# A hybrid block on one core: first attention inputs and masks made ready during the projection, first copies ahead of a root, semaphores raised a stage ahead

## The edit

A new object, `UnitStart`, owns the first unit's queries and keys, the bf16 identity and the two masks, all allocated before the projection. SyncE loads the queries of block 0 of unit 0 after the stores of the projection's block 4 and the keys after those of block 5; GpSimd makes the masks and VectorE the bf16 identity during the projection. In the projection ScalarE's first root moves behind its first three copies. The semaphores of projection and attention are allocated, and raised by GpSimd, before the first expert layer, those of the output stage and the second expert layer before the projection. To make room, `prob[0]` and the two `ao` tiles of the attention lie in `row_slots`, which now lives to the end.

```diff
+class UnitStart:
+    BLOCKS = 1
...
+    def load_queries(self, eng, c):
+        for r, (part, _) in enumerate(PAIRS):
+            src = self.qk_dram[0, part, 0:GD, c * BLK:(c + 1) * BLK].rearrange("(h d) t -> d h t", d=DK)
+            eng.dma_start(self.q0[r * DK:(r + 1) * DK, :, c * BLK:(c + 1) * BLK], src).then_inc(self.first_loaded[c], 16)
...
+    def load_keys(self, eng, c):
...
+    def make_masks(self, pool):
...
 def attention_project(nc, sem, ahead, unit, x_dram, qk_dram, v_dram, ident):
...
                         sp.dma_start(dst, parts[name][u][:, :, h, :]).then_inc(stored[u], 16)
+                if m == per:
+
+                    for i in range(2):
+                        sp.wait_ge(stored[i], ONE + STORES * per // 2)
+                    unit.load_queries(sp, 0)
+                if m == per + 1:
+                    unit.load_keys(sp, 0)
...
+        @block.gpsimd
+        def _(pool):
+            unit.make_masks(pool)
...
-            root(EARLY)
             copy_xt(0)
             copy_xt(1)
             copy_compressed(0)
+            root(EARLY)
...
             statistics(EARLY)
+            nc.vector.tensor_copy(unit.identb[:], ident[:]).then_inc(unit.made, 1)
...
 def attention_units(...)
-        prob = [sb(f"prob{i}", [P, HG, BLK]) for i in range(2)]
+        prob = [row_slots[:, 0:8, :].rearrange("p a d -> p (a d)").rearrange("p (h t) -> p h t", h=HG), sb("prob1", [P, HG, BLK])]
...
-        ao = [sb(f"ao{i}", [P, STEP, GD]) for i in range(2)]
+        ao = [row_slots[:, 8 + i, :].rearrange("p (t c) -> p t c", t=STEP) for i in range(2)]
...
         @block.gpsimd
         def _(pool):
-            nc.gpsimd.memset(mask_rows[:], 0.0).then_inc(s["mask_zero"], 1)
...
             for i in range(SLOTS):
-                if i == 0:
-                    pool.wait_ge(s["made"], ONE + 3)
...
-            first_queries(0)
-            first_queries(1)
+            unit.load_queries(sp, 1)
...
-            for c in range(QB):
-                first_keys_of(c)
+            for c in range(unit.BLOCKS, QB):
+                unit.load_keys(act, c)
...
-            nc.vector.tensor_copy(identb[:], ident[:]).then_inc(s["made"], 1)
...
 def hybrid_block(nc, a, out):
...
+            attention_semaphores = StageSemaphores(nc, LATER_OF_PROJECT + LATER_OF_ATTENTION)
             product_key_memory(nc, f1_sem, "f1_", ...)
-        with StageSemaphores(nc, LATER_OF_ATTENTION) as sem:
-            attention_project(nc, sem, ahead, x2, qk, v, ident)
-            shared.close()
-            attention_units(nc, sem, ...)
-        with StageSemaphores(nc, ["f2_" + name for name in LATER_OF_EXPERTS]) as sem:
+        with attention_semaphores as sem:
+            f2_semaphores = StageSemaphores(nc, ["f2_" + name for name in LATER_OF_NORM + LATER_OF_EXPERTS] + LATER_OF_OUTPUT)
+            with ExitStack() as unit_ctx:
+                unit = UnitStart(nc, sem, unit_ctx, qk)
+                attention_project(nc, sem, ahead, unit, x2, qk, v, ident)
+                attention_units(nc, sem, unit, row_slots, ...)
+        with f2_semaphores as sem:
```

More of the change, by code:

```diff
@@ L1502, in piece_columns, with __init__, sb, attention_project @@
     return min(BLK, (qt + 1) * P - kb * BLK)
-def attention_project(nc, sem, ahead, x_dram, qk_dram, v_dram, ident):
+class UnitStart:
+    BLOCKS = 1
+    def __init__(self, nc, sem, ctx, qk_dram):
+        def sb(name, shape, dt=BF16):
+            return ctx.enter_context(nc.sbuf_tensor("at_" + name, shape, dt))
+        self.nc, self.qk_dram = nc, qk_dram
+        self.q0, self.k0 = sb("q0", [P, HG, SEQ]), sb("k0", [P, HG, SEQ])
+        self.identb, self.mask_rows, self.mask_cols = (sb(n, [P, P]) for n in ("identb", "mask_rows", "mask_cols"))
+        self.first_loaded = [sem(f"at_first_loaded{i}") for i in range(QB)]
+        self.mask_zero, self.made = sem("at_mask_zero"), sem("at_made")
+    def load_queries(self, eng, c):
[3 more added lines that the diff above has]
+    def load_keys(self, eng, c):
+        for i in range(len(PAIRS)):
+            r = (i + len(PAIRS) // 2) % len(PAIRS)
+            src = self.qk_dram[1, PAIRS[r][1], 0:GD, c * BLK:(c + 1) * BLK].rearrange("(h d) t -> d h t", d=DK)
+            eng.dma_start(self.k0[r * DK:(r + 1) * DK, :, c * BLK:(c + 1) * BLK], src).then_inc(self.first_loaded[c], 16)
+    def make_masks(self, pool):
+        nc = self.nc
+        nc.gpsimd.memset(self.mask_rows[:], 0.0).then_inc(self.mask_zero, 1)
+        nc.gpsimd.memset(self.mask_cols[:], 0.0).then_inc(self.mask_zero, 1)
+        pool.wait_ge(self.mask_zero, ONE + 2)
+        nc.gpsimd.affine_select(out=self.mask_rows[:], in_=self.mask_rows[:], compare_op=ALU.is_ge, fill=NEG, base=0,
+                                pattern=[[-1, P]], channel_multiplier=1).then_inc(self.made, 1)
+        nc.gpsimd.affine_select(out=self.mask_cols[:], in_=self.mask_cols[:], compare_op=ALU.is_ge, fill=NEG, base=0,
+                                pattern=[[1, P]], channel_multiplier=-1).then_inc(self.made, 1)
+def attention_project(nc, sem, ahead, unit, x_dram, qk_dram, v_dram, ident):
     with ExitStack() as ctx:
@@ L1760, in attention_plan, with attention_units @@
     return steps, turns, starts, ends, prologue
-def attention_units(nc, sem, out_t, qk_dram, v_dram, ao_dram, ident):
+def attention_units(nc, sem, unit, row_slots, out_t, qk_dram, v_dram, ao_dram, ident):
     steps, turns, starts, ends, prologue = attention_plan()
@@ L1772, in pb @@
             return ctx.enter_context(nc.psum_tensor("at_" + name, shape, F32))
[L1774 to L1777, removed]
+        identb, mask_rows, mask_cols = unit.identb, unit.mask_rows, unit.mask_cols
+        q = [unit.q0] + [sb(f"q{i}", [P, HG, SEQ], BF16) for i in range(1, SLOTS)]
+        k = [unit.k0] + [sb(f"k{i}", [P, HG, SEQ], BF16) for i in range(1, SLOTS)]
         v = [sb(f"v{i}", [P, QT, HG, VC]) for i in range(SLOTS)]
-        prob = [sb(f"prob{i}", [P, HG, BLK]) for i in range(2)]
+        prob = [row_slots[:, 0:8, :].rearrange("p a d -> p (a d)").rearrange("p (h t) -> p h t", h=HG), sb("prob1", [P, HG, BLK])]
         part_max, row_max = [sb(f"part_max{i}", [P, ROWS, QB]) for i in range(QB)], sb("row_max", [P, P])
@@ L1787, in attention_units @@
         p_ring = [pb(f"p_ring{i}", [P, BLK]) for i in range(RING)]
-        names = ("made", "mask_zero", "turn_ready", "turn_taken", "row_max_ready", "m_steps", "m_ready",
+        names = ("turn_ready", "turn_taken", "row_max_ready", "m_steps", "m_ready",
                  "m_loaded", "s_ready", "prob_ready", "pv_done", "out_copied", "ao_steps", "ao_ready", "ones_set", "floor_set", "p_o_zero",
@@ L1791, in attention_units @@
         s = {n: sem("at_" + n) for n in names}
+        s["made"] = unit.made
         loaded = [sem(f"at_loaded{i}") for i in range(SLOTS)]
         v_loaded = sem("at_v_loaded")
-        first_loaded = [sem(f"at_first_loaded{i}") for i in range(QB)]
+        first_loaded = unit.first_loaded
         stored = [sem(f"at_stored{i}") for i in range(2)]
@@ L1828, in _ @@
         def _(sp):
[L1829 to L1833, removed]
             def load(n, i):
@@ L1858, in store @@
                 sp.dma_start(ao_dram[first:first + BLK, g * GD:(g + 1) * GD].rearrange("(t p) c -> p t c", p=P),
-                             ao[b % 2][:]).then_inc(stored[b % 2], 16)
-            first_queries(0)
-            first_queries(1)
+                             ao[b % 2]).then_inc(stored[b % 2], 16)
+            unit.load_queries(sp, 1)
             for turn in prologue:
@@ L1866, in _ @@
             sp.dma_start(v[0][:].rearrange("p t h c -> p (t h c)"), v_dram[0, :, :]).then_inc(v_loaded, 16)
-            first_queries(2)
-            first_queries(3)
+            for c in range(2, QB):
+                unit.load_queries(sp, c)
             for g in range(NST):
@@ L1984, in _ @@
         def _(act):
[L1985 to L1990, removed]
             def copy_out(b):
@@ L2057, in normalise @@
                 dve.wait_ge(s["ao_steps"], ONE + b + 1)
-                nc.vector.tensor_tensor(ao[b % 2][:].rearrange("p t (h c) -> p t h c", h=HG), bank[:, :, :, 0:DK],
+                nc.vector.tensor_tensor(ao[b % 2].rearrange("p t (h c) -> p t h c", h=HG), bank[:, :, :, 0:DK],
                                         recip[:].unsqueeze(3).to_broadcast([P, STEP, HG, DK]), ALU.mult).then_inc(s["turn_taken"], 1)
@@ L2209 @@
 """.split()
+LATER_OF_PROJECT = """
+ap_v_ones ap_var_ready ap_root_ready ap_xln_ready ap_xt_ready ap_xt_copied ap_c_ready ap_c_copied ap_q_ready
+ap_k_ready ap_v_ready ap_first_q ap_first_k ap_rest_q ap_rest_k ap_second_q ap_second_k ap_third_q
+ap_third_k ap_v_copied ap_ln_steps ap_x_loaded0 ap_x_loaded1 ap_x_loaded2 ap_stored0 ap_stored1
+""".split()
+LATER_OF_OUTPUT = """
+ao_wo_loaded ao_turned ao_copied ao_summed ao_rows_loaded0 ao_rows_loaded1 ao_rows_loaded2 ao_x_loaded0
+ao_x_loaded1
+""".split()
 LATER_OF_ATTENTION = """
@@ L2271, in hybrid_block @@
```

(13 more changed lines are left out.)

## The program it belongs to

```python
x = x + memory(layernorm(x))        # neural memory: gradients, then a read
x = x + experts(layernorm(x))       # product-key memory, 4096 experts, top 8, 8 heads
x = x + attention(layernorm(x))     # below
x = x + experts(layernorm(x))

def attention(x):                   # 16 heads of 16, batch 2, 2048 rows
    c_q = x @ W_dq                  # 256 -> 64
    Q = (c_q @ W_uq).reshape(B, S, 16, 16)
    c_kv = x @ W_dkv
    K = (c_kv @ W_uk).reshape(B, S, 16, 16)
    V = (c_kv @ W_uv).reshape(B, S, 16, 16)
    scores = einsum('bqhd,bkhd->bhqk', Q, K) / sqrt(16)
    scores = where(causal, scores, -inf)
    out = einsum('bhqk,bkhd->bqhd', softmax(scores), V)
    return out.reshape(B, S, 256) @ W_o
```

## Baseline

| what | value |
|---|---|
| median of 3 runs | 3468.83 us (3467.43 to 3470.23) |
| the profiled execution, its own time | 3470.43 us |
| its span | 3468.6 us |
| busy: TensorE, VectorE, ScalarE, GpSimd | 92%, 85%, 47%, 20% |
| projection, first transpose to the loads of the attention | 1331.95 to 1420.15 us |
| attention, first loads to the issue of the last store | 1420.15 to 2374.39 us |
| row-score matmuls (line 1898): mean over the attention, mean up to 1460 us | 362 ns, 494 ns |

### One profiled run, no edit

One profiled execution on the slowest core, in us unless ns is written; L12 is line 12 of the kernel. 1 busy time (PEld: TensorE's weight loads), 2 busy tenths in 40 slices (PEclk: granted clock), 3 DMA queues, 4 the chain that ended last, 5 costly groups with the idle time before them and its releaser, 6 DMA issues. The chain is left out here.

```text
span 3468.6 us, 74962 instructions
## 1 busy us (share of the span) xinstructions
PE 3182.9 (92%) x29442; PEld 2231.3 (64%) x29442; DVE 2959.0 (85%) x9044; ACT 1623.6 (47%) x2224; POOL 676.5 (20%) x353
## 2 busy tenths in 40 slices
PE   8998799999999987789999999997789999999997
PEld 7886587878788776333333333334567878787876
DVE  5757899999999995788888888874799999999996
ACT  4534444444444434346666656664344444444431
POOL 0000233333333340200000000000033333333333
PEclk9999999999999998799999999999899999999999
DMA  4224000000000004651112121004200000000000
GB/s 155 77 70 146 7 14 20 11 11 20 11 20 11 17 8 151 163 76 33 34 35 50 33 38 31 8 6 146 64 7 20 11 18 12 11 20 11 20 8 16
DMA packets 130870, 140.56 MB, mean 41 GB/s; under 512 B 29974, under 2 KB 115926, under 8 KB 130518
## 3 DMA queue, kind: packets, MB, share of 16 engines
q1 hardware_dynamic: 120438, 126.33, 13.9%
q10 hardware_dynamic: 10080, 9.44, 0.9%
HBM read 84.75 MB, written 50.59 MB: 39 GB/s over the span
## 5 line engine op out<-in xcount | busy, mean ns | idle before, releaser
L485 PE MATMUL f_p_route<-f_x_w,f_y_hot 128*128 128x64 f16 x8192 | 901.6, 194 | 83.4 <-DVE f_weighted L757 72.2
L509 PE MATMUL f_p_out<-kout_in,f_hidden 128*128 128x256 f16 x6144 | 857.0, 274 | 17.4 <-POOL f_hidden L403 16.1
L498 PE MATMUL f_p_hid<-f_xtc,kin_in 128*128 128x256 f16 x6144 | 856.0, 274 | 5.9 <-ACT f_hidden L594 5.8
L403 POOL TENSOR_TENSOR f_hidden<-f_weighted,f_hidden 128x1024 f16<-128x1024 f32 x256 | 612.6, 2393 | 1274.7 <-DVE f_x_w L747 1270.5
L2026 DVE TENSOR_REDUCE at_part_max<-at_p_ring 128x1 f32<-128x512 f32 (+3 forms) x1280 | 705.7, 603 | 119.3 <-PE at_p_ring L1898 74.7
L485 PEld LDWEIGHTS f_p_route<-f_x_w,f_y_hot 128*128 128x128 f16 x8192 | 693.8, 98 | 132.3 <-issue 97.1
L509 PEld LDWEIGHTS f_p_out<-kout_in,f_hidden 128*128 128x128 f16 x6144 | 603.1, 98 | 197.8 <-issue 118.6
L2007 ACT ACTIVATE at_prob<-at_p_s 128x1024 f32<-128x1024 f32 (+3 forms) x640 | 546.5, 895 | 378.7 <-PE at_p_s L1948 188.5
L498 PEld LDWEIGHTS f_p_hid<-f_xtc,kin_in 128*128 128x128 f16 x6144 | 602.7, 98 | 80.1 <-issue 10.5
L599 ACT CAST f_hidden<-f_weighted 128x1024 f16<-128x1024 f32 x256 | 343.3, 1341 | 585.1 <-DVE f_weighted L757 585.1
L594 ACT ACTIVATE f_hidden<-f_p_hid 128x512 f32<-128x512 f32 x512 | 301.2, 594 | 436.4 <-PE f_p_hid L498 435.8
(11 more groups left out here) (267 smaller groups left out, 3201.1 us busy)
## 6 DMA issues: line engine op xcount, KB each, us to landing
at_q<-qk SPq DMA_DIRECT2D x42, 256.0 KB, 4.6
at_k<-qk SPq DMA_DIRECT2D x42, 256.0 KB, 4.2
x<-f_ln_y SPq DMA_DIRECT2D x32, 256.0 KB, 2.9
xt<-f_ln_xt SPq DMA_DIRECT2D x32, 256.0 KB, 3.5
f_xt_in<-xt SPq DMA_DIRECT2D x32, 256.0 KB, 2.9
f_xres<-x SPq DMA_DIRECT2D x32, 256.0 KB, 2.7
qk<-ap_parts_q SPq DMA_DIRECT2D x16, 384.0 KB, 3.7
qk<-ap_parts_k SPq DMA_DIRECT2D x16, 384.0 KB, 4.8
```

The costliest lines, as they stand in the source:

```text
L403: nc.gpsimd.tensor_tensor(lo, weighted[s % WR], hi, ALU.subtract).then_inc(lo_ready, 1)
L485: last = nc.tensor.matmul(p_route[:, t, :], y_hot[:, s % HR, t // PAIR, :, t % PAIR], x_w[:, s % HR, half, t // PAIR, :, t % PAIR], start= ...
L498: last = nc.tensor.matmul(p_hid[g % 2][:, xp % 2, :], kin_t[:, a, dh, xp * P:(xp + 1) * P], xt[slot][:, b, dh, :], start=i % 6 == 0, stop= ...
L509: last = nc.tensor.matmul(p_out[:, u, :], parts[slot][:, xp, u * P:(u + 1) * P, a], kout[:, b, xp, :], start=g == 0 and i == 0, stop=xp == ...
```

## A guess before measuring

The prediction took idle engines at three stage starts, not the work between, as what counts. Gains of 5.7 + 7.0 + 1.5 = 14.2 us (0.4%) gave 3454.6 us, with 8 chances in 10 for 3449 to 3461.

## On the chip

About level: a run takes 0.37% less time than it did.

The changed kernel takes 3458.56 us (median of 7 runs, 3455.18 to 3460.42) against 3469.57 us before (7 runs, 3467.43 to 3471.53). The ratio is 0.9963 with a 95% interval of 0.9954 to 0.9972: 11.0 us or 0.32% less. 14.2 us had been forecast.

The account below looks back on a forecast made before the run.

Parts of the forecast that it names:

- Attention start: Start of the attention: with block 0 loaded in mid-projection, VectorE's first maxima come earlier, gaining 6.5 to 7.5 us.
- The two risks: Attention start: block 1 must land within 16 maxima, costing under a microsecond; the row of ones stays just ahead of scores.
- Projection start: Start of the projection: copies ahead of the root start some 6.4 us earlier, root about 1.5 us earlier; 5.7 us counted.
- The rest of the projection: Projection after its start: ScalarE and VectorE pace it and carry the shift of 5 to 6.4 us to its end.
- Output stage: Start of the output stage: semaphores raised a stage earlier remove SyncE's lag behind ScalarE's first load, gaining 1.5 us.
- The way to slower: Attention: TensorE stays longer at lower clock, 80 row-score matmuls take 0.63 not 0.38 us, adding 20 us; slower: chance 0.04.

## Looking back

### Why the prediction was right, and where it was wrong

**The main cause.** The kernel became faster because two waits at stage starts went: 7.4 us at the attention's start, where the first 512 queries and keys are already there, and 7.0 us around the projection's start, where the first copies no longer stand behind a root that waits for rows. Some 4.0 us of this was lost again inside the projection to the early loads themselves. With these loads put back at the attention's start the kernel took 3461.1 us, and with the root put back ahead of the copies 3466.3 us, against 3458.6 us with the change and 3469.6 us before. 6.95 + 7.42 - 3.98 us is 10.4 us of the 11.7 us between the two profiles; the remainder is 0.4 us behind the first maximum and 0.9 us ahead of the place where the change acts, and the latter is no more than the scatter of that code between runs: it starts the same statistics between 1305.1 and 1308.7 us in eight profiles.

**Attention start: right.** 6.5 to 7.5 us had been forecast, 7.42 us were measured from the last third part to the first maximum. The two risks that the prediction named stayed without effect. The second block of 512 queries and keys, loaded only in the attention, landed in time: no row score in the first 45 us of the attention waits for a load of queries or keys. The other risk was the rows of ones that the scores need: they were done at 1438.8 us, and the first exponential started at 1442.6 us.

**Projection start: the mechanism right, the size close by two effects that it left out.** The prediction took the copies to start 6.4 us earlier and the root to arrive just as they end, and counted 5.7 us. The first copy did start 6.4 us earlier (1.12 us after the first transposes, 7.56 us before), and ScalarE was free 0.32 us ahead of the root's input. Two clock effects came on top. From the first copy to the first query part it took 8.81 us and not 6.65 us, since TensorE was at half clock for the first queries (1.91 us for four matmuls, 1.03 us at full clock); and the tail of the expert stage, ahead of the projection, took 22.57 us and not 25.24 us. Together they make 6.95 us from the last statistics of the expert stage to the first query part, so that the size of 5.7 us came out as nearly as it did is in part luck. When only the order was put back, with the semaphores still raised early, the whole 7.3 us were lost: the root came 1.6 us earlier than before the change, but the first copies behind it took 8.80 us to the first query part. What the earlier semaphores give when the copies come first was not tried.

**The rest of the projection: the step that failed.** The prediction let the earlier start carry through to the projection's end, and counted nothing for the twelve early loads, because they fall on engines with time to spare. But SyncE's queue also carries the stores for which ScalarE waits two blocks later, and these stores land only just in time: with none of the loads in the projection one wait of 0.39 us was seen. Six loads held SyncE for 5.16 us; the stores behind them were issued 2.4 us later after the first query part than before the change, and ScalarE waited 2.53 us for one of them. It was the place in the queue that cost: from the end of its issue to the end of ScalarE's wait the store took 4.1 us with the burst and 4.2 us without the loads. TensorE stood idle for 2.21 us in that wait, and its granted clock fell. Granted clock (1.00 is full speed) and DMA share (mean busy share of the 16 DMA engines; it can come out a little above 1) by stretches of 5 us, the kernel before and then the changed one (columns: stretch, length, busy time and matmuls of TensorE, granted clock, DMA share, GB/s):

```profile
1400.00:1405.00 5.00, 5.00 (x26) 1.00 0.92 298
1405.00:1410.00 5.00, 4.91 (x23) 1.00 0.87 286
```

```profile
1395.00:1400.00 5.00, 5.00 (x25) 1.00 1.04 326
1400.00:1405.00 5.00, 2.79 (x10) 0.83 0.90 270
1405.00:1410.00 5.00, 2.06 (x6) 0.82 1.05 324
```

The DMA share is higher with the burst (up to 1.05, where before it was 0.87 to 0.92), but a full share is not the cost by itself: with the same loads spread over six blocks it was 1.05 from 1385 to 1390 us, and TensorE was busy throughout at full clock. So the stretch took 71.3 us instead of 67.3 us from the first query part to the last third part. With the loads out of the projection this was 67.27 us, and with the same loads spread over five or six blocks 67.30 us, with waits of 0.2 to 0.4 us: it is the burst, not the bytes. The Trainium skill, page "DMA: Bandwidth & Descriptors", section "Issuing engines are not separate DMA queues", says that transfers interleave on the same 16 engines whoever starts them. No run here tests that in the projection, since the loads were not moved to another engine's queue there. What the traces show is the time of the issue: six loads took SyncE 5.16 and 4.09 us beside the stores and 2.67 us at the attention's start.

**Output stage: half right.** SyncE's first load came 1.85 us earlier after the last normalisation (4.47 us against 6.32 us), and 1.63 us of that went when only these semaphores were raised late again. The output weight then took 0.9 us longer to land, and at the first residual sum 0.8 to 1.0 us was left of the 1.5 us.

**The clock: no slowdown from it.** The way to slower was a longer stay at the lower clock in the attention. It ended sooner: 24 to 34 us after the attention's start the granted clock was 0.79, where before it was 0.50 from 20 to 30 us and 0.70 from 30 to 40 us.

**The sum.** 14.2 us were forecast, 11.0 us measured, inside the range of 3449 to 3461 us. The terms were 5.7, 7.0 and 1.5 us; they came out as 7.0, 7.4 and 1.0 us, and the missing term is 4.0 us of stall. It stays open how much of that term could be had back: with the loads spread and the stall gone, the medians fell by 0.8 and 2.2 us and not by 4 us, with single runs up to 7 us apart. The 13 runs with the burst average 3458.6 us and the 10 with the loads spread 3457.3 us. A stretch behind the place of these edits varies by as much: in the seven profiles of the changed kernel and its variants the attention took 945.1 to 948.6 us from its first maximum to its last normalisation.

### What to carry to other kernels

When a transfer is moved into a stage that has time to spare, look not at the share of its queue but at what else the queue carries and who waits for that next: here ScalarE reuses a buffer two blocks later, and the store that frees it stood behind six loads. Spread in twos and threes over five blocks, and none near the stage's end, the same loads cost nothing that the profile shows. And a short wait can cost more than itself: here 2.5 us of waiting became 4.0 us, because TensorE's granted clock fell behind it.

### What was not expected of the hardware

With the copies first, the low clock falls in one of two places, at nearly the same total. Granted clock of TensorE by stretches of 5 us, in the tail of the expert stage and at the projection's start, of the changed kernel and then of the one with the loads put back at the attention's start (columns as above):

```profile
1305.00:1310.00 5.00, 5.00 (x48) 1.00 0.15 50
...
1330.00:1335.00 5.00, 4.17 (x13) 0.50 0.91 304
1335.00:1340.00 5.00, 5.00 (x16) 0.65 0.01 2
```

```profile
1305.00:1310.00 5.00, 5.00 (x33) 0.67 0.25 86
...
1330.00:1335.00 5.00, 3.07 (x11) 0.72 0.53 161
1335.00:1340.00 5.00, 4.32 (x23) 0.94 0.50 160
```

In the first, TensorE keeps full clock through the tail (22.57 us from the statistics to the next stage's first transposes) and has half clock at the start (9.93 us from there to the first query part). In the second the tail takes 24.84 us and the start 7.33 us. The sums are 32.50 and 32.17 us, and 31.4 to 32.5 us in all six profiles with the copies first. What decides between the two is not shown. It is no law of the kernel either: with the root put back ahead of the copies both places were slow (25.05 and 14.78 us). A comparison that begins at the stage's first instruction would have shown a gain of 4.28 us from the reordering (14.21 less 9.93 us) where 6.95 us came in. The Trainium skill, page "TensorE: Matmul & The Clock Gate", section "Part 1: The HAM clock gate", says that only two levels are granted, 1.2 and 2.4 GHz. The traces agree where a whole stretch stands at one level (0.50 and 1.00, and 1.91 against 1.03 us for the same four matmuls); values between are stretches that hold both.
